# Gated cross-attention and mixture of experts: another grouping of the value matmuls, other places for the row, key, value and head jobs

**Profile.** The page is one execution under the profiler, slowest core; times in us unless marked ns, Lnnn a source line. Parts: engine busy times, 40 slices in busy tenths (PEclk is TensorE's granted clock), DMA queues, the critical chain, the costliest instruction groups (busy, mean ns, idle before and its releaser), DMA issues.

```text
span 140.1 us, 3737 instructions; the slowest of 8 cores (139.3 to 140.2 us)
## 1 busy us (share of the span) xinstructions
PE 127.2 (91%) x1478; PEld 107.7 (77%) x1478; DVE 90.5 (65%) x197; ACT 82.9 (59%) x172; POOL 56.2 (40%) x74
## 2 busy tenths in 40 slices
PE   6889987989998999997987979897999979999993
PEld 3237846978877987886875868786998969999992
DVE  5626998859866767357797647778843454577442
ACT  3176453859867779777764646875646792336400
POOL 5239979877948824963950200004000002400000
PEclk9999999999999999999999999999999999999999
DMA  4883579999950799300499989990000000000000
GB/s 104 173 248 93 130 133 247 231 230 231 218 150 7 163 194 226 80 5 0 84 204 226 203 213 304 299 319 22 0 5 0 5 0 0 5 2 16 0 0 16
DMA packets 5343, 16.75 MB, mean 120 GB/s; under 512 B 1231, under 2 KB 2476, under 8 KB 5326
## 3 DMA queue, kind: packets, MB, share of 16 engines
q1 hardware_dynamic: 5038, 16.25, 48.6%
q10 hardware_dynamic: 288, 0.27, 0.7%
HBM read 7.15 MB, written 0.11 MB: 52 GB/s over the span
## 4 chain that ended last, share of the span: by engine, by line
PE 72%; DVE 16%; issue 3%; DMA 3%; ACT 3%; SPq 1%; ACTq 0%
PE pv_ps L1105 14%; PE prep_ps L1037 12%; PE scores_ps L1092 11%; PE prep_ps L1191 10%; DVE part_max L755 9%; PE misc_ps L1056 5%; PE prep_ps L1175 5%; PE scores_ps L1175 5%; DMA ctx_gelu<-ctxT_dram 3%; DVE max_diag L768 3%; PE misc_ps L1046 2%; PE scores_ps L1010 1%; PE pv_ps L1010 1%; ACT key_full L632 1%; DVE neg_max L763 1%
## 5 line engine op out<-in xcount | busy, mean ns | idle before, releaser
L755 DVE TENSOR_REDUCE part_max<-prep_ps 128x1 f32<-128x500 f32 x84 | 52.7, 673 | 20.5 <-PE prep_ps L1037 20.1
L704 ACT ACTIVATE prob_all<-scores_ps 125x448 f32<-125x448 f32 x96 | 47.0, 547 | 17.6 <-PE scores_ps L1092 17.3
L1092 PE MATMUL scores_ps<-q_quad,keys 97*125 97x224 f32 x192 | 37.0, 281 | 0.5 <-DVE q_quad L778 0.5
L1092 PEld LDWEIGHTS scores_ps<-q_quad,keys 97*125 97x125 f32 x192 | 32.4, 188 | 4.4 <-issue 1.1
L1037 PE MATMUL prep_ps<-key_h,q_h 128*128 128x500 f32 x84 | 35.0, 428 | 0.4 <-DVE q_h L921 0.4
L1105 PE MATMUL pv_ps<-prob_all,val_gelu 125*17 125x112 f32 x768 | 21.5, 260 | 0.0
L1037 PEld LDWEIGHTS prep_ps<-key_h,q_h 128*128 128x128 f32 x84 | 15.7, 190 | 4.5 <-issue 2.9
L1105 PEld LDWEIGHTS pv_ps<-prob_all,val_gelu 125*17 125x17 f32 x768 | 17.5, 97 | 1.8
L540 POOL TENSOR_TENSOR key_l<-key_full,key_h 128x500 fp32r<-128x500 f32 x12 | 15.0, 1254 | 3.1 <-ACT key_full L632 2.4
L528 POOL TENSOR_TENSOR key_h<-key_full,zero 128x500 fp32r<-128x500 f32 x9 | 9.7, 1074 | 5.9 <-ACT key_full L632 5.9
L477 POOL TENSOR_TENSOR var_eps<-mean_var,ln_eps_c 112x1 f32<-112x1 f32 (+1 forms) x3 | 0.6, 193 | 27.8 <-DVE mean_var L745 27.8
(11 more groups left out here) (121 smaller groups left out, 163.1 us busy)
## 6 DMA issues: line engine op xcount, KB each, us to landing
keys<-key_h SPq DMA_DIRECT2D x28, 187.5 KB, 4.5
w<-W_dram SPq DMA_DIRECT2D x8, 512.0 KB, 10.3
keys<-key_l SPq DMA_DIRECT2D x14, 187.5 KB, 4.3
ctx_gelu<-ctxT_dram SPq DMA_DIRECT2D x3, 562.5 KB, 6.3
ctx_gelu<-ctxT_dram SPq DMA_DIRECT2D x3, 187.5 KB, 4.4
keys<-key_h SPq DMA_DIRECT2D x4, 125.0 KB, 2.3
keys<-key_h SPq DMA_DIRECT2D x4, 62.5 KB, 2.0
keys<-key_l SPq DMA_DIRECT2D x2, 125.0 KB, 2.4
```

What stands on the lines that cost most here:

```text
L704: nc.scalar.activation(prob_of(u), scores_ps[0:KP, u % BANKS, 0:HALF], ACT.Exp, scale=SCALE).then_inc(exp_done, 1)
L755: nc.vector.reduce_max(part_max[:, m, g:g + 1], max_bank(b, i)[:, 0:CK], AX_X).then_inc(max_reduced, 1)
L1092: last = mm(scores_ps[0:KP, u % BANKS, (g % 2) * QN:(g % 2 + 1) * QN], keys[0:KS, b % 2, g, t], q_quad[b % 2][0:KS, g], start=True, stop=True)
```

**Starting point.**

- time, median of 3 runs: 144.0 us (143.31 to 144.21)
- the profiled execution: its time, its span: 142.4 us, 140.2 us
- TensorE matmuls, busy: 127.2 us (91%)
- VectorE, busy: 90.5 us (65%)
- ScalarE, busy: 82.9 us (59%)
- GpSimd, busy: 56.2 us (40%)
- granted TensorE clock: full speed in all 40 slices
- chain that ended last: TensorE 72%, VectorE 16%, issue 3%, DMA 3%, ScalarE 3%
- TensorE busy from 23.0 to 46.0 us, 46.0 to 69.0, 69.0 to 92.5: 21.26, 21.98, 20.82 us

**Computes.**

```python
# x (32, 56, 128); ctx (32, 1500, 96); 16 heads of 8
q = heads(layernorm(x) @ Wq + bq)
k, v = heads(ctx @ Wk + bk), heads(ctx @ Wv + bv)
attn = softmax(einsum('bhqd,bhkd->bhqk', q, k) * 8 ** -0.5)
x = x + tanh(g_xattn) * (merge(einsum('bhqk,bhkd->bhqd', attn, v)) @ Wo + bo)
# feed-forward: 8 experts of 512, the best 2 weigh in, normalised
gates = softmax(layernorm(x) @ Wg + bg), masked to the top 2, divided by its sum
x = x + tanh(g_ffn) * sum_e gates[e] * (gelu(layernorm(x) @ W1[e] + b1[e]) @ W2[e] + b2[e])
```

**Patch.** Values are weighted in blocks of eight units instead of six. The row jobs no longer follow two steps behind their last maximum but stand at fixed steps, 8 for the second half of a batch and 21 for the first half of the next; at step 8 a block of values ends just ahead of the row job. The maxima stand at other steps (batch 0 takes 23 instead of 21 of them, batch 3 three instead of six), key jobs move from steps 9, 14, 20 to 10, 14, 18, value jobs to other steps, and the head chain's parts in the third batch from 3, 5, 7, 13 to 3, 6, 11, 19. No computation is added or left out.

```diff
-    GROUP = 6
+    GROUP = 8
     LAG = 2 * SLOTS
...
-    SPREAD = (5, 6, 7, 8, 10, 11, 12, 13, 15, 16, 17, 18, 19, 21, 22, 23)
-    MAX_STEPS = {0: (0, 1, 2, 3, 4, 5, 6, 7, 8, 10, 11, 12, 13, 15, 16, 17, 18, 19, 21, 22, 23),
-                 1: (0, 1, 2, 3, 4) + SPREAD, 2: (0, 1, 2, 3, 4) + SPREAD, 3: (0, 1, 2, 3, 4, 5, 6)}
-    ROW_LAG = 2
-    KEY_STEPS = (9, 14, 20)
-    VALUE_STEPS = {0: (None, 2, 6), 1: (2, 5, 11), 2: (9, 14, 20)}
-    ACC_STEP, HEADS_STEP, PROJECT_STEP, TOKENS_STEP = 3, 5, 7, 13
+    NEXT = tuple(range(5, 17)) + (17, 18, 19, 20, 22, 23)
+    MAX_STEPS = {0: (0, 1, 2, 3, 4, 5) + tuple(range(6, 21)) + (22, 23), 1: (0, 1, 2, 3) + NEXT,
+                 2: (0, 1, 2) + NEXT, 3: (0, 1, 2)}
+    ROW_STEPS = {(0, 1): (0, 8), (1, 0): (0, 21), (1, 1): (1, 8), (2, 0): (1, 21), (2, 1): (2, 8),
+                 (3, 0): (2, 21), (3, 1): (3, 8)}
+    KEY_STEPS = {0: (10, 14, 18), 1: (10, 14, 18)}
+    VALUE_STEPS = {0: (None, 2, 5), 1: (2, 5, 12), 2: (14, 17, 23)}
+    ACC_STEP, HEADS_STEP, PROJECT_STEP, TOKENS_STEP = 3, 6, 11, 19
...
                     nb, i = stream.pop(0)
                     steps[b, step].append(("max", nb, i))
-                    if i in (FIRST_MAXES - 1, NM - 1):
-                        late = STEPS * b + step + ROW_LAG
-                        steps[late // STEPS, late % STEPS].insert(0, ("row", nb, int(i == NM - 1)))
             if b + 2 < B:
-                for g, step in enumerate(KEY_STEPS):
+                for g, step in enumerate(KEY_STEPS[b]):
                     steps[b, step].append(("key", b + 2, g))
...
         assert not stream
+        for (nb, n), place in ROW_STEPS.items():
+            steps[place].insert(0, ("row", nb, n))
```

**Outcome.** The kernel now needs 3.4% less time.

| | before | changed |
|---|---|---|
| time, median of 4 runs | 143.69 us (143.31 to 144.21) | 139.37 us |
| ratio to before, 95% interval | | 0.966 (0.957 to 0.976) |
| profiled execution: time, span of its slowest core | 142.4, 140.2 us | 139.78, 137.3 us |
| core 6, full clock in both: span | 140.2 us | 135.2 us |
| core 6: start of the first score to end of the last matmul | 114.3 us | 109.8 us |

The account below looks back on a forecast made before the run. The prediction took TensorE to bound the kernel in the attention loop: 144.0 - 3.5 (gaps) - 0.7 (turns) + 0.7 (what comes back) = 140.5 us, between 138.6 and 143.0, faster by over 1% with chance 0.76.

Parts of the forecast that it names:

- TensorE bounds the loop: In the attention loop TensorE works almost without a gap; the change can save only its gaps and turns between kinds of work.
- the row jobs wait for VectorE's diagonal of maxima: TensorE waited 3.0 us in four waits before row jobs; later places should remove most of it.
- Savings in gaps: Waits before row jobs (3.0 us) and the head chain's two on the shared bank (0.8 us each): 3.5 of 4.6 us saved.
- The sum: Whole kernel: 144.0 less 3.5 for gaps, less 0.7 for turns, plus 0.7 coming back, giving 140.5 us.
- What comes back: Denser maxima in the loop leave VectorE no slack, and a new wait on the shared bank: 0.7 us charged for both.
- Turns: TensorE entering and leaving value blocks: twelve blocks instead of sixteen save four turns of 0.1 to 0.25 us, 0.7 us.
- The way to the other side: VectorE and ScalarE's exponentials fall behind 0.5 us in each of twelve blocks: 145.8 us; slower by over 1% had chance 0.07.

**Why the prediction was right on the time, and which of its terms were not.**

The main cause of the measured 3.4% is that TensorE, which bounds the loop, no longer arrives at the jobs of the shared bank misc_ps before VectorE has made their input. These are the row jobs, which turn VectorE's folded maxima into a row, and the head chain, which brings the first two batches through their projection during the third. Both have to move together for that. With blocks of six again and all jobs at their new places the kernel took 139.43 us, ratio 0.970 (0.963 to 0.976), as much gain as the whole change. With the rows, maxima and keys moved and the head chain left it was 0.993, with the head chain moved and the rest left 1.002.

- *TensorE bounds the loop, and the row jobs wait for VectorE's diagonal of maxima: right.* By the starts of its matmuls TensorE came 4.25 us late to the seven row jobs of the loop before, and 0.7 us after. The prediction had the new row jobs three to five steps behind their last maximum; by the tables it is three to six. Putting them back to two steps in the changed kernel cost 8.6 us: TensorE came 7.7 us late to them, and the granted clock fell on every core.
- *Savings in gaps, 3.5 of 4.6 us: too small.* By the traces the row jobs gave 3.5 us, the projection and the value job behind the tokens 1.9 us more, less 0.2 us at the heads: 5.2 us. The sum had left out a fifth row job, which waited 0.5 us for ScalarE's val_gelu. The profile's list of waits, from which the term was taken, counts from a modelled end of a matmul; the starts show a fifth to a third more for the same gap (1.08 us behind a score, of which 0.11 is the ordinary step, listed as 0.81).
- *What comes back, 0.7 us: too small, about 1.9 us.* The largest part was not in the term: ScalarE's copy of the row. TensorE ran ahead of this copy into q_quad and then stood before the first scores of two batches, 0.92 and 0.71 us instead of 0.24. That VectorE would be short of time in the denser maxima was nearly without effect: one maximum at 0.49 us behind a score instead of 0.11 is the largest such gap. That holds though the prediction had the run of maxima too short: it said up to fifteen successive steps, and by the tables it is 21 in the first batch and 16 in the next two.
- *Turns, 0.7 us from twelve blocks instead of sixteen: the size was right, the gain isn't there.* A block of six takes 1.28 us to the next kind of work, one of eight 1.66 us, so 0.19 us for a unit and 0.14 us for the turn out of it; the turn in costs 0.20 instead of 0.11 us. That is 0.23 us for a turn and 0.9 us for four. But the longer run between blocks took as much back: the heads, behind a block when blocks were of six, wait 0.8 us more with blocks of eight. With full clock the cores took 135.0 us with blocks of six and 135.4 with eight, and the ratios (0.970, 0.966) do not differ beyond their intervals. The Trainium skill, "TensorEngine Tiling (Array Packing)", section Key Properties, says that a change of tiling mode drains TensorE. The trace agrees as far as 0.20 us instead of 0.11 us at the first product of a block can show it.
- *The savings were added up as if each stood alone: this failed.* Measured on cores at full clock, with blocks of six the rows, maxima and keys alone save 1.5 us, the head chain alone 0.8 us, both together 5.1 us. In the third batch the two share the bank and VectorE's order. With the maxima ending early, VectorE's fold of them (1.2 us) stands ahead of the old head chain and its heads wait 1.6 us; with the old rows, the moved tokens, the head chain's last part, stand ahead of the row job, which waits 1.5 us. That batch took 23.5 us before, 24.6 with the first alone, 22.7 with the second alone, 20.9 with both. As the change moved both, its sum was not hurt by this.
- *The way to the other side, that with longer blocks VectorE falls behind: real, but not with these places.* Blocks of eight without the new places took 150.84 us, ratio 1.050, of which 3.2 us show on cores at full clock; the rest came with a lowered clock. At the row job of step 7 in the fourth batch the block had stood just ahead, at unit 6; at unit 8 it stands behind, and the wait grew from 0.74 to 2.21 us.

So the time, 139.4 us against 140.5 predicted, came out of two terms that were 1.7 and 1.2 us too small, with opposite signs, and a term (the turns) that the blocks of eight gave back. That it lies so near is in part luck.

What stays open: how much of the gain belongs to the steps of the maxima, of which the fourth batch lost three, and how much to the steps of the row, key and value jobs. In the changed kernel putting the rows back costs more than the whole gain, but with blocks of six it was not tried.

**What to carry to other kernels.**

When one engine bounds a loop and another prepares inputs for single jobs in it, place each such job by what the second engine still has in front of it, and right behind a stretch in which the first one needs nothing from it; a long block is such a stretch, and moving the block moves the place. Jobs that share a bank or an engine's order have to be moved together: here each part alone gave almost nothing, and the block size that "saves switching" was worth nothing by itself. Read a wait off the starts of the instructions around it, not off modelled ends.

**What the runs showed of the hardware.**

The waits came with a second price that the prediction didn't have: the granted clock of TensorE. With the rows put back to two steps, TensorE was busy 1.78 of 3.00 us and 1.62 of 3.20 us in two stretches of one core, and after each the clock went from the upper of its two levels (2.4 GHz) to the lower (1.2 GHz) for a while (mean 0.60 and 0.59 of full in the following stretches); eight matmuls of a value job, 1.04 us at full clock, took 1.83 us there, as the timeline of TensorE on that core shows:

```profile
51.41 1.83 PE L1056 MATMUL misc_ps<-query_w,ctx_gelu 97*125 97x128 f32 x8 [0.34 <-ACT q_quad L640]
```

All eight cores showed it in every run of that kernel, five to seven with blocks of eight alone, none to three with the kernel before or the changed one in the runs that the ratios use. That the waits are the cause is read from this order in time; no run held the one and changed the other. With blocks of eight alone the full-clock cores are 3.2 us slower than before, while the time, set by the slowest core, is 7 us longer. The Trainium skill, "TensorE: Matmul & The Clock Gate", section "A second HAM failure mode: psum-queue depth-cycling", tells of a kernel whose frequent short idle times between groups of matmuls let the clock swing. The two stretches agree with that, as the longest single wait in the first of them was 1.2 us.
